# Decision trees: four trees in eight node tiles instead of two trees in four

**Profile.** The page is one execution under the profiler, slowest core; times in us unless marked ns, Lnnn a source line. Parts: engine busy times, 40 slices in busy tenths (PEclk is TensorE's granted clock), DMA queues, the critical chain, the costliest instruction groups (busy, mean ns, idle before and its releaser), DMA issues.

```text
span 260.1 us, 3599 instructions
## 1 busy us (share of the span) xinstructions
PE 251.8 (97%) x1211; PEld 195.5 (75%) x1211; DVE 175.2 (67%) x381; ACT 194.0 (75%) x291; POOL 187.5 (72%) x144
## 2 busy tenths in 40 slices
PE   8999999998989999999999999999999999999994
PEld 3589886776767778878877777778887777777772
DVE  3999788776386638855697529856677547556663
ACT  2387789777699757889478957888576968776871
POOL 2352429979779884999499985999479877885980
PEclk9999999999999999999999999999999999999999
DMA  7900000000000000000000000000010001000101
GB/s 212 414 11 3 1 0 3 0 0 0 5 0 0 0 3 0 0 1 3 0 1 0 3 0 0 0 3 0 0 40 3 1 1 40 3 0 0 40 0 40
DMA packets 5201, 5.40 MB, mean 21 GB/s; under 512 B 384, under 2 KB 4672, under 8 KB 4928
## 3 DMA queue, kind: packets, MB, share of 16 engines
q1 hardware_dynamic: 4672, 4.78, 5.4%
q10 hardware_dynamic: 512, 0.40, 0.5%
HBM read 4.14 MB, written 1.05 MB: 20 GB/s over the span
## 4 chain that ended last, share of the span: by engine, by line
PE 88%; DVE 6%; DMA 2%; POOL 2%; issue 1%; ACT 0%; DVEq 0%; SPq 0%
PE ps L920 33%; PE ps L885 11%; PE ps L887 11%; PE ps L886 11%; PE ps L916 5%; PE ps L784 4%; PE ps L820 2%; PE ps L808 2%; DMA xs<-in_x 2%; PE ps L852 1%; PE ps L798 1%; PE ps L983 1%; PE ps L964 1%; PE ps L972 1%; DVE act_buf L688 1%
## 5 line engine op out<-in xcount | busy, mean ns | idle before, releaser
L329 POOL TENSOR_TENSOR al<-act_buf,ah 128x1024 fp32r<-128x1024 f32 x63 | 149.8, 2400 | 39.0 <-ACT ah L474 38.8
L460 ACT ACTIVATE act_buf<-ps,col_sb 128x512 f32<-128x512 f32 x64 | 43.9, 686 | 32.0 <-PE ps L916 16.2
L474 ACT CAST ah<-act_buf 128x1024 fp32r<-128x1024 f32 x63 | 66.2, 1051 | 2.0
L885 PE MATMUL ps<-xh,win_lo 128*128 128x512 f32 x128 | 57.3, 447 | 1.7 <-DVE xl L559 1.7
L920 PE MATMUL ps<-ah,wout_lo 128*128 128x512 f32 x128 | 52.5, 410 | 0.0
L887 PE MATMUL ps<-xh,win_hi 128*128 128x512 f32 x128 | 50.5, 395 | 0.0
L920 PE MATMUL ps<-ah,wout_hi 128*128 128x512 f32 x128 | 50.5, 394 | 0.0
L886 PE MATMUL ps<-xl,win_hi 128*128 128x512 f32 x128 | 50.5, 394 | 0.0
L668 DVE TENSOR_SCALAR side<-ps,col_sb 128x512 bf16<-128x512 f32 x32 | 24.0, 751 | 35.6 <-PE ps L916 35.5
L660 DVE TENSOR_SCALAR dec<-ps,col_sb 128x512 bf16<-128x512 f32 x32 | 23.9, 748 | 33.6 <-PE ps L887 33.5
L688 DVE SCALAR_TENSOR_TENSOR act_buf<-ps,col_sb,side 128x512 f32<-128x512 f32 x64 | 45.1, 747 | 1.1
(11 more groups left out here) (106 smaller groups left out, 289.8 us busy)
## 6 DMA issues: line engine op xcount, KB each, us to landing
xs<-in_x SPq DMA_DIRECT2D x4, 256.0 KB, 4.7
act_buf<-in_w_in SPq DMA_DIRECT2D x1, 1024.0 KB, 7.2
act_buf<-in_w_out SPq DMA_DIRECT2D x1, 1024.0 KB, 9.1
out_tokens<-xs SPq DMA_DIRECT2D x3, 256.0 KB, 2.3
bits<-in_bits_c SPq DMA_DIRECT2D x1, 576.0 KB, 10.1
sq_sb<-in_squares ACTq DMA_DIRECT2D x1, 256.0 KB, 4.2
out_tokens<-xs SPq DMA_DIRECT2D x2, 128.0 KB, 1.9
qk_sb<-in_q_k ACTq DMA_DIRECT2D x1, 64.0 KB, 3.2
```

The source lines that it names most:

```text
L329: nc.gpsimd.tensor_tensor(al[:, a, :, :], act_buf[:, a, :, :], ah[:, a, :, :].bitcast(F32), ALU.subtract).then_inc(low_ready, 1)
L460: nc.scalar.activation(act_buf[:, t % ABUF, j, :], ps[j][:], ACT.Silu, bias=bias[:, 4 * q + j:4 * q + j + 1]).then_inc(inner_acts, 1)
L474: nc.scalar.copy(ah[:, a, :, :], act_buf[:, a, :, :]).then_inc(high_ready, 1)
L885: nc.tensor.matmul(bank, lo, rhi, start=start, stop=False)
```

**Old kernel.**

| what | value |
|---|---|
| median of 3 runs | 263.14 us (262.2 to 264.43) |
| the profiled execution: own time, span | 262.65 us, 260.1 us |
| granted TensorE clock | 0.999 |
| TensorE matmul (PE), busy | 251.8 us (97%) |
| ScalarE (ACT), busy | 194.0 us (75%) |
| GpSimd (POOL), busy | 187.5 us (72%) |
| VectorE (DVE), busy | 175.2 us (67%) |

**Reference program.**

```python
# 8 trees (PAR) of depth 7, 255 nodes each; x is layer-normed, B x 128
logits = x @ W_in.T + b_in
decisions = (logits > 0).astype(jnp.int32).reshape(B, PAR, N_NODES)
acts = jax.nn.silu(logits).reshape(B, PAR, N_NODES)
current = jnp.zeros((B, PAR), dtype=jnp.int32)
dmap = jax.nn.one_hot(current, N_NODES)
for d in range(DEPTH):                  # walk down: one node a level is active
    moves = jnp.take_along_axis(decisions, current[..., None], axis=2)[..., 0]
    current = (current - (2 ** d - 1)) * 2 + moves + (2 ** (d + 1) - 1)
    dmap = dmap + jax.nn.one_hot(current, N_NODES)
out = (acts * dmap).reshape(B, WIDTH) @ W_out.T

x = x + attention_a(layernorm(x))
x = x + trees(layernorm(x))
x = x + attention_b(layernorm(x))       # decayed causal attention
x = x + trees(layernorm(x))
```

**Modification.** A pair of units now holds four trees in eight tiles: tile 0 has levels 0 to 4 of four trees, tile 1 level 5, tiles 2 and 3 the left and right children on level 6, and the four tiles of the odd unit the leaves. Only tiles 0 and 1 get penalty products, so half as many are issued. The masks of level 6 come from tile 1 as before; the masks of the leaves come from tiles 2 and 3 in PSUM, each with two comparisons against the negated bias, multiplied with the side of the parent. Outputs lag by one unit: unit n issues both output steps of unit n-1. In the first unit two pieces of attention (`a_output(2)`, `a_turn(3)`) stand ahead of the logits and ahead of the penalty products.

```diff
             def right_side(i, q):
-                dve.wait_ge(logits_masked, 2 * n + 1)
-                wait(dve, leaf_masked, 2 * (n - 2) + 2)
+                dve.wait_ge(logits_masked, n + 1)
+                wait(dve, sides_ready, 2 * n)
...
+            def child(i, q, j, bank, t, step_tile, sides, n_side):
+                nc.vector.scalar_tensor_tensor(out=act_buf[:, t % ABUF, step_tile, :], in0=bank[:],
+                                               scalar=bias[:, 4 * q + j:4 * q + j + 1], in1=sides[:, n_side, :],
+                                               op0=ALU.add, op1=ALU.mult).then_inc(masked, 1)
+            def children(i, q):
+                n, t = UNITS * i + q, 2 * q + 1
+                dve.wait_ge(left_ready, n // 2 + 1)
+                wait(dve, low_ready, STEPS * i + t - ABUF + 1)
+                for j in range(2):
+                    dve.wait_ge(child_done, 3 * n + j + 1)
+                    child(i, q, 2 + j, ps[2 + j], t, j, side, j)
+            def leaf_sides(i, q, j):
+                n = UNITS * i + q
+                wait(dve, masked, 3 * n)
+                for op, right in ((ALU.is_gt, 1), (ALU.is_le, 0)):
+                    nc.vector.scalar_tensor_tensor(out=leaf_side[:, 2 * j + right, :], in0=ps[2 + j][:],
+                                                   scalar=nbias[:, 4 * q + 2 + j:4 * q + 3 + j], in1=side[:, j, :],
+                                                   op0=op, op1=ALU.mult).then_inc(sides_ready, 1)
             def leaves(i, q):
...
+                for j in range(4):
+                    t = 2 * q + j // 2
+                    if j % 2 == 0:
+                        wait(dve, low_ready, STEPS * i + t - ABUF + 1)
+                        dve.wait_ge(sides_ready, 4 * (n // 2) + j + 2)
+                    dve.wait_ge(child_done, 3 * (n - 1) + 2 + j + 1)
+                    child(i, q, j, ps[j], t, j % 2, leaf_side, j)
 # VectorE, unit
-                decide(i, q)
-                right_side(i, q)
-                left_side(i, q)
-                leaves(i, q)
+                if q % 2 == 0:
+                    decide(i, q)
...
+                if q % 2 == 0:
+                    right_side(i, q)
+                    left_side(i, q)
+                    children(i, q)
+                    leaf_sides(i, q, 0)
+                else:
+                    leaf_sides(i, q - 1, 1)
+                    if q == 3 and mixes(i - 1):
+                        ...                       # xn and its statistics, which stood behind unit 2
+                    leaves(i, q)
                 if n == 0:
                     a_stats_of_residual(1)
 # ScalarE, unit
-                silu_inner(i, q)
+                if q % 2 == 0:
+                    silu_inner(i, q, 0)
+                    if n == 0:
+                        a_copy(GROUPS - 1)
+                    silu_inner(i, q, 1)
+                else:
+                    silu_pair(i, 2 * q)
...
-                silu_leaf(i, q)
+                silu_pair(i, 2 * q + 1)
 # TensorE, logits: what a bank waits for
-                if j < 2:
-                    wait(pe, inner_acts, 2 * (n - 1) + j + 1)
+                if q % 2 == 0:
+                    wait(pe, masked, 3 * n - 3 + j)
+                elif j < 2:
+                    pe.wait_ge(inner_acts, n + j)
+                    if j == 1:
+                        pe.wait_ge(left_ready, n // 2 + 1)
                 else:
-                    wait(pe, leaf_masked, 2 * (n - 1) + j - 1)
+                    pe.wait_ge(sides_ready, 4 * (n // 2) + 2 * (j - 1))
 # TensorE, unit
-                logits(i, q, 0)
-                logits(i, q, 1)
-                if q == 1 and i:
-                    outputs(i - 1, 7)
-                logits(i, q, 2)
-                penalise(i, q)
+                for j in range(3):
+                    logits(i, q, j)
+                if n == 0:
+                    for b in range(BPG):
+                        a_turn(GROUPS - 1, b)
...
+                if q % 2 == 0:
+                    penalise(i, q)
                 logits(i, q, 3)
                 if n == 0:
-                    a_output(2)
-                    for b in range(BPG):
-                        a_turn(GROUPS - 1, b)
                     return
+                if n == 1:
+                    a_output(3)
...
+                before = i if q else i - 1
+                outputs(before, (2 * q - 2) % STEPS)
...
+                outputs(before, (2 * q - 1) % STEPS)
```

More of the change, by code:

```diff
@@ L41 @@
 NODES = 2 ** (DEPTH + 1) - 1
-LAST = 2 ** (DEPTH - 1)
+TOP = 2 ** (DEPTH - 2)
+PACK = P // TOP
 UNITS = 4
@@ L91, in hybrid_kernel @@
         scal = col_sb[:, 2 * TREES:]
+        nbias = sb("nbias", [P, 2 * TREES])
         win_hi = sb("win_hi", [P, 2 * TREES, P], F32R)
@@ L109, in hybrid_kernel @@
         lnd = sb("lnd", [P, GROUPS, GT])
-        yz = sb("yz", [P, GROUPS, GT])
+        yz = sb("yz", [P, 2, GT])
         vt = sb("vt", [P, GROUPS, TILES, D])
@@ L125, in hybrid_kernel @@
         dec = sb("dec", [P, DBUF, GT], BF16)
-        side = sb("side", [P, 2, 2, GT], BF16)
+        side = sb("side", [P, 2, GT], BF16)
+        leaf_side = sb("leaf_side", [P, 4, GT], BF16)
         act_buf = sb("act_buf", [P, ABUF, 2, GT])
@@ L207, in hybrid_kernel @@
         logits_masked = sem("logits_masked")
-        leaf_done = sem("leaf_done")
+        child_done = sem("child_done")
+        nbias_ready = sem("nbias_ready")
         right_ready = sem("right_ready")
         left_ready = sem("left_ready")
-        leaf_masked = sem("leaf_masked")
+        masked = sem("masked")
+        sides_ready = sem("sides_ready")
         inner_acts = sem("inner_acts")
-        leaf_acts = sem("leaf_acts")
+        pair_acts = sem("pair_acts")
         high_ready = sem("high_ready")
@@ L246, in hybrid_kernel, with masked_until @@
         stored = sem("stored")
+        def masked_until(i, t):
+            return 6 * (2 * i + t // 4) + (0, 2, 4, 6)[t % 4]
         block = ctx.enter_context(nc.Block())
@@ L313, in _ @@
                 wout_part(part)
-            a_norm(GROUPS + 1)
-            a_shift_of(1)
             def rsqrt(n, i):
@@ L337, in unit @@
                     rsqrt(1, i - 1)
-                if n in (2, 4):
-                    a_norm(GROUPS + 1 + n // 2)
-                    a_shift_of(1 + n // 2)
+                g = {1: 1, 2: 2, 4: 3}.get(n)
+                if g:
+                    a_norm(GROUPS + g)
+                    a_shift_of(g)
                 if q == 0 and mixes(i - 1):
@@ L407, in a_slot @@
                     act.wait_ge(y_done, g + 1)
-                    nc.scalar.copy(yz[:, g, :], ps[g * BPG + 1][:]).then_inc(y_ready, 1)
+                    nc.scalar.copy(yz[:, g % 2, :], ps[g * BPG + 1][:]).then_inc(y_ready, 1)
                     a_values(g)
@@ L416, in a_slot @@
                     act.wait_ge(columns_in, 16)
+                    nc.scalar.mul(nbias[:], bias, -1.0).then_inc(nbias_ready, 1)
                     nc.scalar.activation(edec[:, 0:1], scal[:, 0:1], ACT.Exp, scale=-1.0).then_inc(exp_scal, 1)
@@ L449, in normalise, with silu_inner, silu_pair, high @@
                 last.then_inc(ready, 1)
-            def silu_inner(i, q):
+            def silu_inner(i, q, j):
                 n, t = UNITS * i + q, 2 * q
[L453 to L469, removed]
+                if j == 0:
+                    wait(act, low_ready, STEPS * i + t - ABUF + 1)
+                act.wait_ge(*((logits_masked, n + 2), (left_ready, n // 2 + 1))[j])
+                nc.scalar.activation(act_buf[:, t % ABUF, j, :], ps[j][:], ACT.Silu,
+                                     bias=bias[:, 4 * q + j:4 * q + j + 1]).then_inc(inner_acts, 1)
+            def silu_pair(i, t):
+                act.wait_ge(masked, masked_until(i, t))
+                nc.scalar.activation(act_buf[:, t % ABUF, :, :], act_buf[:, t % ABUF, :, :],
+                                     ACT.Silu).then_inc(pair_acts, 1)
+            def high(i, t):
                 s, a = STEPS * i + t, t % ABUF
-                act.wait_ge(ready, value)
+                act.wait_ge(*((inner_acts, s // 2 + 2) if t % 4 == 0 else (pair_acts, s - s // 4)))
                 wait(act, acts_used, s - ABUF + 1)
                 nc.scalar.copy(ah[:, a, :, :], act_buf[:, a, :, :]).then_inc(high_ready, 1)
-            def last_leaf(n, t):
+            def last_leaf(i, t):
                 a = t % ABUF
@@ L480, in last_leaf @@
                 for j in range(2):
-                    act.wait_ge(leaf_masked, 2 * n + j + 1)
+                    act.wait_ge(masked, masked_until(i, t) - 1 + j)
                     nc.scalar.activation(act_buf[:, a, j, :], act_buf[:, a, j, :], ACT.Silu).then_inc(act_tile, 1)
@@ L497, in unit @@
                 n = UNITS * i + q
-                if q == 1 and i:
-                    take_ffn(i)
-                silu_inner(i, q)
-                high(i, 2 * q, inner_acts, 2 * n + 2)
+                if q % 2 == 0:
```

(146 more changed lines are left out.)

**Estimate beforehand.** TensorE was taken as the limit (88% of the chain of waits): 263.1 - 6.5 (products) + 3.2 (opening) + 1.8 + 1.2 (stalls in the rounds) + 1.6 (tail) = 264.4, stated as 264.0 us, range 259 to 268.5 us.

**Effect.** The kernel now needs 1.4% less time.

The changed kernel takes 259.33 us (median of 6 runs, 258.35 to 260.38); the kernel before took 263.16 us in the same comparison. The ratio is 0.9857, 95% interval 0.9827 to 0.9887: 1.4% faster, where 264.0 us was forecast. Three of the six runs, at a granted TensorE clock of 1.0, took 258.35 to 258.59 us, and three, at a mean clock of 0.993, took 260.08 to 260.38 us; the profiled one is of the first kind. The profiled execution has a span of 256.8 us, 3.3 us under that of before.

A forecast was written before the change was run, and what follows sets the result against it.

The forecast's parts named there:

- 32 fewer penalty products: On TensorE's path: 32 of 64 penalty matmuls removed, forecast to save 6.5 us.
- the opening: First pair of units: attention matmuls move ahead of the penalty and statistics come between leaf sides, about +3.2 us.
- the rounds: Stalls after the first pair: 1.8 us for two early pairs with residual or low-part work, 1.2 us for six others.
- the tail: Seventh step's low part takes 2.40 us on GpSimd with less TensorE work left to hide it, +1.6 us.
- the six stalls of 0.2 us: Pairs without mixing work: TensorE stalls some 0.2 us each before overwriting the fourth tile, 1.2 us for six.
- The price of a product: Penalty matmul on TensorE: 5% of 260.1 us, 13.0 us for 64, so 0.20 us each.
- VectorE's longer chain: VectorE goes from ten to thirteen operations a pair; last leaf side ready 5.7 us after the right side began.

**Why the prediction was wrong.**

The prediction said 264.0 us, about no change: 6.5 us saved by 32 fewer penalty products (the matmuls that push the logits off a tree's path down), and 7.8 us of new TensorE waits (3.2 in the first pair of units, called the opening, 3.0 in the rounds, 1.6 in the tail). The change made the kernel 1.4% faster, 259.33 us against 263.16 us.

**The main cause.** TensorE is the limit, and half the penalty products are gone. Left out of the kernel before and nothing else changed, they gave 4.0 us (261.99 to 257.95 us). Put back into the changed kernel, they cost 4.3 us (1.65%), and the rest of the change is then 0.7 us slower than the kernel before (262.65 against 261.99 us). So the products account for the whole gain, and all else in the change nearly cancels. In rounds 2 to 5, with the mixing of the third layer, the gain is almost the products alone: units 8 to 24 take 111.25 instead of 115.24 us, 3.99 us less, of which eight pairs of products are 3.5 us (8 x 0.44) and two waits of 0.17 and 0.18 us that are gone 0.35 us.

**The step that failed: new waits were added without taking off the old ones.** The forecast let all but the products cost 7.8 us; with the products put back, it cost 0.7 us. In total the new waits came out near the forecast. In the trace of the changed kernel, intervals between TensorE's matmuls exceed the usual pitch by 3.7 us in the opening (0.32, 0.75, 0.98 and 1.69), 2.3 us in the rounds (0.89, 0.28, 0.61, 0.33 and 0.19) and 1.4 us in the tail: 7.5 us, where 7.8 us were forecast. That they agree so well is partly luck: the opening's were larger than forecast, the six stalls of 0.2 us forecast for pairs of units without mixing work are 0.1 us or nothing, and 0.8 us of the rounds' waits (0.28, 0.33 and 0.19) are not for leaf masks at all. But the kernel before had 3.5 us of such waits of its own: 0.79 us for a low part in unit 1, 1.24 us for the low part of round 1's input, 0.88 us for a decision, and three of 0.17 to 0.19 us for decisions that VectorE made late, behind its statistics. All are gone. And the attention work that now runs ahead of the first logit fills idle time: the first logit starts only 0.87 us later, though 1.71 us of matmuls (31.73 to 33.44 us) now stand ahead of it, 0.8 us gained. Then 7.5 - 3.5 - 0.8 = 3.2 us of cost stand against 7.1 us of products, a sum of -3.9 us; the spans differ by -3.3 us, and some waits of 0.1 us that are not listed make up part of the rest. The prediction held the old waits fixed as if they belonged to the program, though the view of waits of the kernel before showed 1.7, 0.7 and 0.6 us of them.

**Why the old waits went.** That they are gone is seen in the traces; why is in part argued. The wait for round 1's input is met no more, and the longer opening is not the reason: in the changed kernel the low part ends 0.42 us ahead of the logit that needs it (61.73 and 62.15 us), and with the two pieces of attention of the opening put back it ends just as far ahead (60.75 and 61.16 us). What the new order sets ahead of this logit is one more output step, 1.40 us, which would account for it; no run took that step out alone. The waits for decisions, as far as the order of work tells, came from VectorE's chain of decision, penalty, side and leaves in each unit, which pushed the statistics of one unit into the next unit's decision. Now only every second unit has this round trip through TensorE: VectorE's idle time until a decision or a right side could start was 69 us before (33.5 and 35.5) and is 37.5 us after (22.5 and 15.0).

**The price of a product** was taken as 0.20 us from its share of the chain of waits, which the page rounds to 5%. In the timeline a pair lengthens TensorE's stream by 0.44 us, 7.1 us for 16 pairs, against the 6.5 us of the sum, and the chain's unrounded 5.3% gives about the same, 0.43 us a pair. This error is small. But neither figure is what the removal is worth: about 3 us of it fall into waits in either kernel, since in the places where TensorE waits for VectorE or GpSimd a saved matmul only lengthens the wait.

**VectorE's longer chain** was the right thing to fear and was sized about right: without the four operations a pair that make the leaves' masks, the changed kernel takes 252.43 us, 5.8 us less. The forecast put no stall into the rounds with mixing work, and that held: with and without these operations, units 8 to 24 take the same 111.25 us, though VectorE is 81% busy there in the changed kernel.

**The opening** cost 2.0 us net and was forecast at 3.2 us less the saved products, 2.8 us. With its two pieces of attention put back behind the fourth tile the opening is 1.8 us shorter in the trace, counted from the same operation ahead of it; by time (ratio 0.9829 against 0.9857, intervals overlapping) this stays open. **The tail** was near: TensorE sits idle for 1.25 us until GpSimd's low part is there, where 1.6 us was forecast.

The Trainium skill, "Perfetto Trace Analysis", section "Optimization Strategy", advises to find the gaps on the engine that limits and what ends them. The traces here agree: the gaps of the kernel before were 3.5 us, nearly as much as the whole gain of 3.8 us.

**What to carry to other kernels.**

When a change alters the order of work around a saturated engine, list the waits that engine has now and ask of each whether it will still be there; new waits replace old ones, and work moved ahead of an existing wait is partly free (here 1.71 us of matmuls delayed the next one by 0.87 us). Price a removed instruction by the start-to-start interval of the instructions around it, and then expect less wherever another engine ends a wait behind it: here 7.1 us of matmuls were worth 4.0 to 4.3 us. Work added to an engine that was not the limit cost here only in stretches where the limiting engine had nothing else to do: the opening, the rounds without mixing and the tail. When two traces are compared, compare a point ahead of the change first: here one execution was 0.8 us late before the first node tile.

**What the runs showed of the hardware.**

The matmul behind the first float32r matmul after a bf16 product starts 0.42 us later instead of 0.23 us, while the float32r matmul itself starts only 0.03 us behind the second product (medians over the 32 pairs of the kernel before). Summed over the four intervals (0.24, 0.23, 0.03 and 0.42 us), less two of the usual pitch, a pair of bf16 products of 512 columns costs 0.44 us, about that of two float32r matmuls.

In one execution of the changed kernel with the products put back, TensorE's granted clock stood at 0.50 (1.2 GHz) from about 43.6 to 47.3 us, behind four waits of the opening; sixteen matmuls of 128 columns took 3.19 us there instead of 1.95 us. In the profiled execution of the changed kernel it stayed at 1.0 behind much the same waits.
